# Reordering scores, maxima, exponentials and copies in the two short attentions of a decoder kernel

## What was changed

TensorE now issues the scores of pair p+2 ahead of the transposes of pair p. ScalarE exponentiates the two units of pair p+1 ahead of copying out the even unit of pair p. VectorE takes both maxima of pair p+2 between the two inversions of pair p+1, and copies out the odd unit of pair p after them; before it copied first, and alternated inversion and maximum. No instruction is added or removed, and the sizes of the buffers are as before.

```diff
@@ VectorE
                 for p in range(-1, STEPS + 3):
+                    if 2 * p + 2 < U:
+                        invert_sums(2 * p + 2)
+                    for u in (2 * p + 4, 2 * p + 5):
+                        if u < U:
+                            row_max(u)
+                    if 2 * p + 3 < U:
+                        invert_sums(2 * p + 3)
                     if 0 <= p < STEPS:
                         probs_out(2 * p + 1)
-                    for u in (2 * p + 2, 2 * p + 3):
-                        if u < U:
-                            invert_sums(u)
-                        if u + 2 < U:
-                            row_max(u + 2)
@@ ScalarE
                 for p in range(STEPS):
-                    probs_out(2 * p)
                     for u in (2 * p + 2, 2 * p + 3):
                         if u < U:
                             exps(u)
+                    probs_out(2 * p)
@@ TensorE
                 for p in range(STEPS + 2):
+                    if p + LOOK < STEPS:
+                        score(p + LOOK)
                     if p < STEPS:
                         transpose_probs(2 * p)
                         transpose_probs(2 * p + 1)
-                    if p + LOOK < STEPS:
-                        score(p + LOOK)
```

## What the kernel has to compute

```python
# sa: 16 heads of 32, causal
att = jnp.einsum('bhqd,bhkd->bhqk', q, k) / math.sqrt(32)
att = jnp.where(causal[None, None, :, :], jnp.float32(-1000000000.0), att)
att = jax.nn.softmax(att, axis=-1)
out = jnp.einsum('bhqk,bhkd->bhqd', att, v)      # then @ w_out
# gq: 32 query heads of 16, keys and values in 8 groups, no mask,
#     the same softmax; keys and values come from the context
```

## The kernel as it stood

| what | value |
|---|---|
| time, median of 3 runs | 3783.56 us |
| time of the profiled execution | 3786.86 us |
| its span in the profile | 3785.0 us |
| TensorE matmul, busy over the span | 3249.7 us (86%) |
| VectorE / ScalarE / GpSimd, busy over the span | 2039.4 / 1743.2 / 1492.8 us |
| granted TensorE clock, mean of the span | 0.905 |
| first and last exponential of `sa` | 54.0 and 373.4 us |
| first and last exponential of `gq` | 2912.0 and 3342.2 us |

### Its profile

The page is one execution under the profiler, slowest core; times in us unless marked ns, Lnnn a source line. Parts: engine busy times, 40 slices in busy tenths (PEclk is TensorE's granted clock), DMA queues, the critical chain, the costliest instruction groups (busy, mean ns, idle before and its releaser), DMA issues. The chain is left out here.

```text
span 3785.0 us, 53782 instructions
## 1 busy us (share of the span) xinstructions
PE 3249.7 (86%) x17236; PEld 2186.4 (58%) x17332; DVE 2039.4 (54%) x4041; ACT 1743.2 (46%) x4658; POOL 1492.8 (39%) x1101
## 2 busy tenths in 40 slices
PE   7899799999999993465689898989995888859999
PEld 5666344444444441222477777777774666647777
DVE  4333566666666654888466656566664444342221
ACT  3333466666666664445444444444442455441111
POOL 2121355555554551111166676676774333310000
PEclk8888899999999996777799999999996877779999
DMA  2000100000000003111322322323223101030000
GB/s 78 33 33 23 39 15 19 14 19 11 22 11 22 11 14 117 36 42 35 108 95 77 124 78 92 112 89 101 90 68 111 41 6 46 23 135 34 33 22 12
DMA packets 76080, 198.23 MB, mean 52 GB/s; under 512 B 5792, under 2 KB 7328, under 8 KB 72736
## 3 DMA queue, kind: packets, MB, share of 16 engines
q1 hardware_dynamic: 75936, 196.27, 15.6%
HBM read 162.56 MB, written 33.69 MB: 52 GB/s over the span
## 5 line engine op out<-in xcount | busy, mean ns | idle before, releaser
L778 POOL TENSOR_TENSOR ma_probs<-ma_probs,ma_rsum 128x512 f32<-128x512 f32 x512 | 520.3, 1040 | 487.4 <-DVE ma_rsum L798 487.2
L1573 POOL TENSOR_TENSOR sb_terms<-sb_terms 128x1040 f32<-128x1040 f32 (+2 forms) x160 | 518.7, 3242 | 339.6 <-DVE sb_terms L1656 332.0
L792 DVE TENSOR_REDUCE ma_negmax<-ma_scores 128x1 f32<-128x512 f32 x512 | 327.3, 681 | 124.6 <-PE ma_scores L934 123.8
L859 ACT ACTIVATE ma_probs<-ma_scores,ma_negmax 128x512 f32<-128x512 f32 x512 | 347.7, 686 | 20.1 <-DVE ma_negmax L792 15.5
L943 PE MATMUL ma_work<-ma_ident,ma_probs 128*128 128x128 f32 x2048 | 309.6, 284 | 10.1 <-DVE ma_kT_low L806 6.9
L943 PEld LDWEIGHTS ma_work<-ma_ident,ma_probs 128*128 128x128 f32 x2048 | 217.5, 141 | 136.2 <-issue 112.2
L881 ACT COPY ma_probsT<-ma_work 128x512 f32<-128x512 f32 x256 | 149.9, 586 | 215.6 <-PE ma_work L943 215.6
L954 PE MATMUL ma_obank<-ma_probsT,ma_v 128*64 128x512 f32 x1024 | 247.8, 605 | 0.8 <-ACT ma_probsT L881 0.8
L1656 DVE TENSOR_SCALAR sb_terms<-sb_idx,sb_table 128x520 f32<-128x520 int32 x512 | 241.2, 542 | 0.0
L320 POOL TENSOR_TENSOR gq_probs<-gq_probs,gq_rsum 128x512 f32<-128x512 f32 x128 | 132.9, 1039 | 233.9 <-DVE gq_rsum L382 233.8
L1730 ACT ACTIVATE sb_probs<-sb_ring,sb_negmax 128x128 f32<-128x128 f32 x256 | 90.5, 365 | 282.8 <-DVE sb_negmax L1631 282.8
(11 more groups left out here) (318 smaller groups left out, 7709.0 us busy)
## 6 DMA issues: line engine op xcount, KB each, us to landing
sb_w_raw<-in_sb_packs SPq DMA_DIRECT2D x66, 768.0 KB, 4.6
sb_wv_raw<-in_sb_w_quads SPq DMA_DIRECT2D x16, 1024.0 KB, 5.5
sb_idx<-in_tm_indices SPq DMA_DIRECT2D x32, 260.0 KB, 2.7
looked_up<-sb_found SPq DMA_DIRECT2D x32, 260.0 KB, 5.0
tm_row_low<-looked_up SPq DMA_DIRECT2D x5, 1040.0 KB, 12.0
sa_x<-in_x SPq DMA_DIRECT2D x4, 1024.0 KB, 9.2
sa_xres<-in_x SPq DMA_DIRECT2D x4, 1024.0 KB, 7.6
stream<-sa_y SPq DMA_DIRECT2D x4, 1024.0 KB, 5.2
```

What stands on the lines that cost most here:

```text
L778: pool.tensor_tensor(probs[:, r, :], probs[:, r, :], rsum[:, r:r + 1].broadcast_to([P, D]), ALU.mult).then_inc(probs_ready, 1)
L792: dve.tensor_reduce(negmax[:, u % KEPT:u % KEPT + 1], scores[u % RING][:, :], AX.X, ALU.max, negate=True).then_inc(negmax_ready, 1)
L859: act.activation(probs[:, r, :], scores[u % RING][:, :], ACT.Exp, bias=negmax[:, r:r + 1], accum_out=sums[:, r:r + 1]).then_inc(exps_ready, 1)
L1573: pool.tensor_tensor(out, left, right, ALU.add).then_inc(sums_made, 1)
```

## Measured

The kernel now needs 4.5% less time.

| | before | after |
|---|---|---|
| time, median of 4 runs | 3783.32 us | 3613.25 us |
| profiled execution, time and span | 3786.86, 3785.0 us | 3608.54, 3606.6 us |
| TensorE matmul busy over the span | 3249.7 us (86%) | 3158.0 us (88%) |
| granted TensorE clock, mean | 0.905 | 0.934 |
| first and last exponential of sa | 54.0, 373.4 us | 55.8, 321.9 us |

The ratio is 0.9547 with a 95% interval of 0.9531 to 0.9564: 170 us less.

What follows compares the result with a forecast made beforehand. The prediction took a loop to bind sa and gq: TensorE waits for probabilities while ScalarE's next exponentials stand behind a copy awaiting transposes. Waits saved (70 us) plus clock (26 us) took 3783.6 to about 3688 us, range 3635 to 3742.

Steps and rivals of the forecast that it cites:

- the mechanism: In sa and gq, exponentials no longer stand behind the copy, and TensorE does a later pair's scores while GpSimd multiplies.
- TensorE is the fullest engine and lacks ready work: TensorE busy 83.5 of 92 us in a stretch of sa, 93.1 of 110 in gq, waiting 96.1 us for probabilities.
- Some 70 of the 96.1 us of waits go: In sa and gq, some 70 us of TensorE's 96.1 us wait for normalized probabilities ahead of the transposes disappear.
- the first and last pairs of each group keep their waits: In sa and gq, each group's first and last pairs still wait for probabilities, so only some 70 of 96.1 us go.
- The clock adds 26 us: In gq, granted clock rises from 0.77 to about 0.83, worth about 7% of TensorE's 374 busy us, some 26 us.
- One maximum more ahead of each second inversion could cost 63 us: On VectorE, each of 96 pairs comes 0.66 us later with nothing won: 3847 us; slower by over 0.2% had chance 0.05.

## Afterwards

### Why the time fell by almost twice what was forecast

The forecast was 3688 us, within 3635 to 3742; measured were 3613.25 us, 170 us less than before instead of 96. The direction and the mechanism held; one term of the sum was far too small. The two stages that were touched are sa, the self attention of layer 0, and gq, the cross attention of layer 1.

**The main cause.** The new order closes most of TensorE's gaps in sa and gq: its idle time there fell by 75 us, and its busy time by 99 us, as its granted clock rose with them. In the old order one loop ran through four engines: exponentials stood in ScalarE's list behind a copy, the copy needed transposes, the transposes needed the normalized probabilities of the exponentials before: TensorE waited 96.1 us for them over both stages. Taking exponentials ahead of the copy opens it, and TensorE's scores ahead of the transposes fill what remains. Both are needed: with ScalarE's part left out the kernel took 3846.5 us, 57 us more than before; with TensorE's part left out 3746.4 us, 43 us less; with VectorE's part left out 3672.4 us, 117 us less; with ScalarE's part alone 3729.2 us, 55 us less. The parts don't add up, as another engine's list becomes the next loop: in gq, without ScalarE's part TensorE's scores waited 100.1 us for exponentials, without TensorE's part VectorE's maxima waited 141.0 us for scores, and without VectorE's part its copies waited 121.2 us for transposes.

**TensorE is the fullest engine and lacks ready work: right.** Its wait ahead of the transposes, 96.1 us over both stages, fell to 1.6 us.

**Some 70 of the 96.1 us of waits go: right in size, in part by luck.** TensorE's idle time in the two stages fell by 75 us. The sub-step that the first and last pairs of each group keep their waits was wrong in place: the transposes keep next to nothing, and instead the scores wait for exponentials, 12.7 us in gq and 8.4 us in sa, about as much as the transposes had been expected to keep.

**The clock adds 26 us: this is the step that failed.** It took a rise in gq from 0.77 to about 0.83, for which it had no measured value, and none in sa. (Four times 93.1 are 372, not 374 us, which changes nothing.) Granted were 0.92 in gq and 0.96 in sa (0.88 before), and TensorE's busy time, with the same instructions, fell by 73.5 and 25.2 us: 99 us where 26 were put down. 75 + 99 is 174 of the 178 us between the two profiled spans. The page before held the hint, in its 40 slices of the span (busy tenths of TensorE, and its granted clock in tenths):

```profile
PE   7899799999999993465689898989995888859999
...
PEclk8888899999999996777799999999996877779999
```

In the long run of full slices, the sixth to the 15th, both rows stand at 9; the slices of gq, in the 32nd to 35th place, stand at 8 in the first and at 7 or 8 in the second. A stage that is made full should be priced at the clock of a full stage, not at a few hundredths more. That price is an upper end: from 473.1 to 1419.4 us, which are those full slices, the granted clock was 1.00, at which the busy 400.7 us of gq and 336.4 us of sa before would fall by 92 and 40 us (an estimate), 132 together where 99 were measured, as 0.92 and 0.96 were granted.

The clock did not follow from the sum of the gaps alone. With ScalarE's part alone TensorE was idle for 58 of the 433 us of gq and was granted 0.82; in the old order with transposes of the identity added it was idle for 61 of 453 us and was granted 0.91; with ScalarE's part left out it was idle for 122 of 502 us, more than the 75 of 476 us before the change, and was granted 0.79 against 0.77.

That the clock is a cause of its own is shown by those added transposes: they raised it in gq from 0.77 to 0.91, and the whole kernel took 3744.4 us against 3789.1 with 576 transposes more; four per gap in fewer places gave 3754.9 against 3784.5. So the clock alone brought some 30 to 45 us with such filling, its own cost included. How much of the 99 us it could bring in the old order without that cost stays open. The Trainium skill, "TensorE: Matmul & The Clock Gate", section "Part 1: The HAM clock gate (the "warmup" mystery)", says that "the default state is throttled, and activity releases the throttle"; the trace with added transposes agrees, 0.77 to 0.91 by added activity alone.

**One maximum more ahead of each second inversion could cost 63 us: not so here,** as the scores are mostly ready by then: VectorE's wait for them in gq fell from 35.7 to 25.6 us. Where they are not, the wait is real: with TensorE's part left out, VectorE's wait for scores in gq was 141.0 us, and 39.7 with ScalarE's part alone. That it then cost time, about 12 us by the ratios of 0.989 with ScalarE's and VectorE's parts together and 0.9858 with ScalarE's alone, is not shown, as the intervals overlap.

### What to carry to other kernels

Where several engines each run a list in order, write down for every list what its next waiting call holds up behind it, and move the work that another engine will soon need ahead of work that only empties a buffer; a reorder that leaves one of the lists out can lose (57 us here, without ScalarE's) because the loop then goes another way. When a change closes TensorE's gaps, price the busy time that is left at the granted clock of a stretch of the same profile in which TensorE is full, as the upper end of what the clock can give, and add that to the waits saved. Work added only to raise the clock has a cost of its own, which here took most of what the clock gave.

### What the runs showed of the hardware

A granted clock can be bought with useless work: 576 added transposes of the identity made the kernel 1.2% faster (3744.4 against 3789.1 us).

The recorded durations of ScalarE's exponentials grow when they run without a wait, while their starts stay about 0.345 us apart, so a longer duration is not a slower engine there. In gq the minimum, median and maximum went from 357/383/412 to

```profile
L477 ACT ACTIVATE gq_probs<-gq_scores,gq_negmax x512: 358/440/607, 2856.3 to 3167.6; 128x128 f32<-128x128 f32 x171
```

and the timeline after, with starts 0.34 and 0.35 us apart, shows durations of 0.50 us and more:

```profile
2966.35 0.50 ACT L477 ACTIVATE gq_probs<-gq_scores,gq_negmax 128x128 f32<-128x128 f32 x1
...
2966.70 0.50 ACT L477 ACTIVATE gq_probs<-gq_scores,gq_negmax 128x128 f32<-128x128 f32 x1
...
2967.04 0.51 ACT L477 ACTIVATE gq_probs<-gq_scores,gq_negmax 128x128 f32<-128x128 f32 x1
```
